# Weights beside x of the first group, DVE's late bias for units 0 to 3, two residuals on POOL, and group 14 stored by units

### Which function is being tuned?

```python
def _L0_cond_ref(x, u, v, b, W, fc_bias):
    inch = x.shape[-1]                                        # 256
    r = v.shape[-1]                                           # 16
    z1 = jnp.einsum('bfi,bir->bfr', x, v[:, 0]) / inch
    z = jnp.einsum('bfr,bor->bfo', z1, u[:, 0]) / r
    y = jnp.einsum('bfi,oi->bfo', x, W) + fc_bias + z + b
    return jax.nn.gelu(y, approximate=False)
# u and v are both the side input, b is cond_1024
x = x + _L0_cond_ref(x, side, side, cond_1024[:, None, :], L0_cond_W, L0_cond_fc_bias)
```

### Which lines change?

The host puts each half of the weights behind the matching half of x of group 0, and both come in one transfer each; the side inputs v and u of the first four groups come in one transfer per group, and x of groups 2 and 3 in one each. Units 2 and 3 lose their seed and get the bias from DVE like units 0 and 1. The gelu of units 2 and 3 writes to a buffer in SBUF, and POOL adds their residual. Five matmuls on zeros come at the start where there were seven. Group 14 is stored by units.

```diff
-LATE_BIAS = 2
+LATE_BIAS = 4
+WARM_UPS = 5
+BY_POOL = (2, 3)
+WHOLE = G - 2
+def x_at(g, c):
+    return c * (BANK + (D if g == 0 else 0))
+def side_at(g):
+    return X_LEN + (C * D if g == 0 else 0)
+def pieces(g):
+    if g >= EARLY:
+        return {"all": (0, IN_LEN)}
+    side = {"side": (side_at(g), V_LEN + U_LEN)}
+    if g < 2:
+        return {"x0": (0, side_at(g) // C), "x1": (side_at(g) // C, side_at(g) // C), **side}
+    return {"x": (0, X_LEN), **side}
...
+        def wait_added(engine, u):
+            if u in BY_POOL:
+                engine.wait_ge(added_by_pool, u - BY_POOL[0] + 1)
+            else:
+                engine.wait_ge(added, u + 1 - (len(BY_POOL) if u > BY_POOL[0] else 0))
...
             for g, piece in ((0, "x0"), (0, "x1"), (1, "x0")):
                 load_piece(g, piece)
             sp.dma_start(cond_fc[:, :], bias_in).then_inc(bias_landed, 16)
-            for g, piece in ((1, "x1"), (0, "v"), (1, "v")):
+            for g, piece in ((1, "x1"), (2, "x"), (0, "side"), (1, "side"), (3, "x"), (2, "side"), (3, "side")):
                 load_piece(g, piece)
-            for g in (2, 3):
-                load_piece(g, "x0")
-                load_piece(g, "x1")
-            for piece in ("u", "v"):
-                for g in ((0, 1) if piece == "u" else (2, 3)):
-                    load_piece(g, piece)
-            for g in (2, 3):
-                load_piece(g, "u")
...
-            for g in range(G - AHEAD, LAST):
+            for g in range(G - AHEAD, WHOLE):
                 store(g)
-            for u in range(2 * LAST, UNITS):
+            for u in range(2 * WHOLE, UNITS):
                 unit, lo, hi = unit_of(u)
                 at = unit % 2 * BANK
-                sp.wait_ge(added, u + 1)
-                sp.dma_start(out[LAST, :, at + lo:at + hi], x_unit(unit, lo, hi)).then_inc(part_stored, 16)
+                wait_added(sp, u)
+                sp.dma_start(out[unit // C, :, at + lo:at + hi], x_unit(unit, lo, hi)).then_inc(part_stored, 16)
... POOL
             for k in range(K):
+                if k == 2:
+                    pool.wait_ge(added_by_pool, len(BY_POOL))
                 pool.wait_ge(z_ready, k + 1)
...
+                if k == 1:
+                    pool.wait_ge(z_crossed, 4)
+                    for n, u in enumerate(BY_POOL):
+                        pool.wait_ge(gelu_done, u + 1)
+                        nc.gpsimd.tensor_tensor(x_unit(u), h[n][:, :], x_unit(u), ALU.add).then_inc(added_by_pool, 1)
... ScalarE
-            for c in range(C):
-                act.dma_start(w_raw[:, c, :], wT[:, c, :]).then_inc(w_landed[c], 16)
...
             def seed(u):
-                if u >= BANKS:
-                    act.wait_ge(added, u - BANKS + 1)
+                if u - BANKS in BY_POOL:
+                    act.wait_ge(gelu_done, u - BANKS + 1)
+                elif u >= BANKS:
+                    wait_added(act, u - BANKS)
                 else:
-                    act.wait_ge(opened, BANKS)
+                    act.wait_ge(opened, WARM_UPS)
                     act.wait_ge(bias_ready, 1)
                 nc.scalar.copy(by_sample(y_of(u)), bias_of(u)).then_inc(seeded, 1)
...
-                nc.scalar.activation(y_of(u), y_of(u), ACT.Gelu).then_inc(gelu_done, 1)
+                to = h[BY_POOL.index(u)][:, :] if u in BY_POOL else y_of(u)
+                nc.scalar.activation(to, y_of(u), ACT.Gelu).then_inc(gelu_done, 1)
...
             split_x_unit(2)
             split_x_unit(3)
-            seed(2)
-            seed(3)
             split_x_unit(4)
             split_x_unit(5)
... DVE
                 if k == 0:
                     for u in range(LATE_BIAS):
                         add_bias(u)
-                for n in range(2):
-                    add_residual(4 * k + n)
+                for u in (4 * k, 4 * k + 1):
+                    add_residual(u)
                 if 2 * k + 4 < G:
                     split_x(2 * k + 4)
-                for n in range(2, 4):
-                    add_residual(4 * k + n)
+                for u in (4 * k + 2, 4 * k + 3):
+                    if u not in BY_POOL:
+                        add_residual(u)
... TensorE
             def finish(k):
-                for g in (2 * k, 2 * k + 1):
-                    if g < EARLY:
-                        pe.wait_ge(landed[g]["u"], 16)
                 pe.wait_ge(z_crossed, 2 * (k + 1))
...
-            for n in range(BANKS):
+            for n in range(BANKS - WARM_UPS, BANKS):
                 nc.tensor.matmul(py[n][:, :], zeros[:, 0:P], zeros[:, :], start=True, stop=True).then_inc(opened, 1)
```

More of the change, by code:

```diff
@@ L23 @@
 IN_LEN = X_LEN + V_LEN + U_LEN
-PIECES = {"x0": (0, BANK), "x1": (BANK, BANK), "v": (X_LEN, V_LEN), "u": (X_LEN + V_LEN, U_LEN)}
 EARLY = 4
@@ L42, in unit_of, with low_rank_layer @@
     return UNITS - 2, (u - UNITS + 2) * BANK // 2, (u - UNITS + 3) * BANK // 2
-def low_rank_layer(nc, packed, wT, bias_in, out):
+def low_rank_layer(nc, first, packed, bias_in, out):
     with ExitStack() as ctx:
@@ L54, in sem @@
             return ctx.enter_context(nc.semaphore(name))
-        raw = [sb(f"raw{g}", [P, IN_LEN], F32) for g in range(G)]
-        w_raw = sb("w_raw", [P, C, D], F32)
+        raw = [sb(f"raw{g}", [P, side_at(g) + V_LEN + U_LEN], F32) for g in range(G)]
         w_hi = sb("w_hi", [P, C, D], F32R)
@@ L67, in low_rank_layer @@
         parity = sb("parity", [P, 2], F32)
+        h = [sb(f"h{u}", [P, BANK], F32) for u in BY_POOL]
         mask = sb("mask", [P, 2, 2, F], F32)
@@ L73, in low_rank_layer @@
         py = [psum(f"py{s}", [P, BANK]) for s in range(BANKS)]
-        landed = [{piece: sem(f"landed_{piece}_{g}") for piece in (PIECES if g < EARLY else ("all",))}
-                  for g in range(G)]
-        w_landed = [sem(f"w_landed{c}") for c in range(C)]
+        landed = [{piece: sem(f"landed_{piece}_{g}") for piece in pieces(g)} for g in range(G)]
         bias_landed = sem("bias_landed")
@@ L100, in low_rank_layer @@
         added = sem("added")
+        added_by_pool = sem("added_by_pool")
         def x_of(g):
@@ L105, in x_unit, with w_raw @@
         def x_unit(u, lo=0, hi=BANK):
-            return raw[u // 2][:, u % 2 * BANK + lo:u % 2 * BANK + hi]
+            at = x_at(u // 2, u % 2)
+            return raw[u // 2][:, at + lo:at + hi]
+        def w_raw(c, lo=0, hi=D):
+            at = x_at(0, c) + BANK
+            return raw[0][:, at + lo:at + hi]
         def v_of(g, c, pair):
-            at = X_LEN + (c * PAIRS + pair) * PR
+            at = side_at(g) + (c * PAIRS + pair) * PR
             return raw[g][:, at:at + PR]
         def u_of(k, tile, layer):
-            at = X_LEN + V_LEN + layer % 2 * P
+            at = side_at(2 * k + layer // 2) + V_LEN + layer % 2 * P
             return raw[2 * k + layer // 2][PR * tile:PR * (tile + 1), at:at + P]
@@ L135, in load_piece @@
             def load_piece(g, piece):
-                at, n = PIECES[piece]
-                sp.dma_start(raw[g][:, at:at + n], packed[g, :, at:at + n]).then_inc(landed[g][piece], 16)
+                at, n = pieces(g)[piece]
+                source = packed[g - 1, :, at:at + n] if g else first[:, at:at + n]
+                sp.dma_start(raw[g][:, at:at + n], source).then_inc(landed[g][piece], 16)
             def store(g):
-                sp.wait_ge(added, 2 * (g + 1))
-                sp.dma_start(out[g], x_of(g)).then_inc(stored[g % 2], 16)
+                wait_added(sp, 2 * g + 1)
+                if g == 0:
+                    sp.dma_start(out[0].rearrange("p (c n) -> p c n", c=C),
+                                 raw[0][:, 0:side_at(0)].rearrange("p (c n) -> p c n", c=C)[:, :, 0:BANK]) \
+                        .then_inc(stored[0], 16)
+                else:
+                    sp.dma_start(out[g], x_of(g)).then_inc(stored[g % 2], 16)
             for g, piece in ((0, "x0"), (0, "x1"), (1, "x0")):
@@ L145, in _ @@
             sp.dma_start(cond_fc[:, :], bias_in).then_inc(bias_landed, 16)
-            for g, piece in ((1, "x1"), (0, "v"), (1, "v")):
+            for g, piece in ((1, "x1"), (2, "x"), (0, "side"), (1, "side"), (3, "x"), (2, "side"), (3, "side")):
                 load_piece(g, piece)
-            for g in (2, 3):
-                load_piece(g, "x0")
-                load_piece(g, "x1")
-            for piece in ("u", "v"):
-                for g in ((0, 1) if piece == "u" else (2, 3)):
-                    load_piece(g, piece)
-            for g in (2, 3):
-                load_piece(g, "u")
             for g in range(EARLY, G):
-                sp.dma_start(raw[g][:, :], packed[g]).then_inc(landed[g]["all"], 16)
+                load_piece(g, "all")
                 if g >= AHEAD:
                     store(g - AHEAD)
-            for g in range(G - AHEAD, LAST):
+            for g in range(G - AHEAD, WHOLE):
                 store(g)
-            for u in range(2 * LAST, UNITS):
+            for u in range(2 * WHOLE, UNITS):
```

(36 more changed lines are left out.)

### What did one profiled run look like?

The page is one execution under the profiler, slowest core; times in us unless marked ns, Lnnn a source line. Parts: engine busy times, 40 slices in busy tenths (PEclk is TensorE's granted clock), DMA queues, the critical chain, the costliest instruction groups (busy, mean ns, idle before and its releaser), DMA issues.

```text
span 72.4 us, 1760 instructions
## 1 busy us (share of the span) xinstructions
PE 67.0 (92%) x715; PEld 50.3 (70%) x715; DVE 46.4 (64%) x70; ACT 51.1 (71%) x88; POOL 8.9 (12%) x24
## 2 busy tenths in 40 slices
PE   3999899999999999999999999999999999999900
PEld 1316486778768887778687886888788868878800
DVE  3229771839995589375965399258937596574830
ACT  0758999056997899189937996589928992775520
POOL 3004100840004000400022000400040002200000
PEclk9999999999999999999999999999999999999999
DMA  0999999999999999999999899727060707037494
GB/s 0 227 392 371 377 368 397 421 404 424 413 399 421 409 425 418 413 435 402 336 360 309 347 343 370 286 79 276 34 256 0 285 14 290 0 161 290 186 383 140
DMA packets 7063, 21.47 MB, mean 297 GB/s; under 512 B 784, under 2 KB 2448, under 8 KB 7056
## 3 DMA queue, kind: packets, MB, share of 16 engines
q1 hardware_dynamic: 6768, 21.11, 76.1%
q10 hardware_dynamic: 288, 0.26, 1.0%
HBM read 12.98 MB, written 8.39 MB: 295 GB/s over the span
## 4 chain that ended last, share of the span: by engine, by line
PE 84%; DMA 6%; SPq 2%; ACT 2%; issue 1%; DVE 1%; ACTq 0%
PE py L340 60%; PE py L412 12%; PE pz L395 11%; DMA raw<-packed 6%; SPq L137 2%; ACT py L219 1%; ACT x_hi L206 1%; SPq L145 1%; DVE raw L294 1%; ACT py L226 1%; ACTq L218 0%
## 5 line engine op out<-in xcount | busy, mean ns | idle before, releaser
L294 DVE TENSOR_TENSOR raw<-py,raw 128x512 f32<-128x512 f32 (+1 forms) x33 | 20.8, 669 | 9.1 <-ACT py L226 9.0
L340 PE MATMUL py<-x_hi,w_hi 128*128 128x512 f32 (+1 forms) x64 | 26.2, 410 | 0.4 <-ACT py L219 0.4
L226 ACT ACTIVATE py<-py 128x512 f32<-128x512 f32 (+1 forms) x33 | 17.5, 559 | 10.5 <-PE py L412 8.8
L340 PE MATMUL py<-x_lo,w_hi 128*128 128x512 f32 (+1 forms) x64 | 24.8, 387 | 0.0
L340 PE MATMUL py<-x_hi,w_lo 128*128 128x512 f32 (+1 forms) x64 | 24.5, 383 | 0.0
L275 DVE TENSOR_TENSOR x_lo<-raw,x_hi 128x1024 fp32r<-128x1024 f32 x12 | 14.6, 1220 | 5.5 <-ACT x_hi L211 5.5
L219 ACT COPY py<-bias 128x512 f32<-128x512 f32 (+1 forms) x31 | 16.7, 571 | 1.8 <-DVE raw L294 1.8
L340 PEld LDWEIGHTS py<-x_hi,w_hi 128*128 128x128 f32 x64 | 12.0, 188 | 4.6 <-ACT py L219 1.0
L211 ACT CAST x_hi<-raw 128x1024 fp32r<-128x1024 f32 x12 | 12.5, 1043 | 2.5 <-DMA raw<-packed 2.5
L340 PEld LDWEIGHTS py<-x_hi,w_lo 128*128 128x128 f32 x64 | 12.0, 188 | 2.7 <-issue 0.2
L340 PEld LDWEIGHTS py<-x_lo,w_hi 128*128 128x128 f32 x64 | 12.0, 188 | 2.1
(11 more groups left out here) (18 smaller groups left out, 9.2 us busy)
## 6 DMA issues: line engine op xcount, KB each, us to landing
raw<-packed SPq DMA_DIRECT2D x12, 768.0 KB, 8.4
outT<-raw SPq DMA_DIRECT2D x15, 512.0 KB, 5.1
raw<-packed SPq DMA_DIRECT2D x8, 256.0 KB, 4.5
raw<-packed SPq DMA_DIRECT2D x8, 128.0 KB, 4.8
w_raw<-wT ACTq DMA_DIRECT2D x2, 128.0 KB, 3.9
outT<-raw SPq DMA_DIRECT2D x1, 256.0 KB, 2.4
outT<-raw SPq DMA_DIRECT2D x2, 128.0 KB, 2.4
cond_fc<-bias_in SPq DMA_DIRECT2D x1, 129.0 KB, 4.2
```

The costliest lines, as they stand in the source:

```text
L226: nc.scalar.activation(y_of(u), y_of(u), ACT.Gelu).then_inc(gelu_done, 1)
L294: nc.vector.tensor_tensor(x, y_of(u), x, ALU.add).then_inc(added, 1)
L340: return nc.tensor.matmul(y_of(u), w[:, c, o * P:(o + 1) * P], x[g % XR][:, c * BANK + lo:c * BANK + hi], start=u < LATE_BIAS and (n, c) = ...
```

### What were the times without the change?

| | before |
|---|---|
| time, median of 3 (lowest to highest) | 74.5 us (74.22 to 74.73) |
| profiled execution, its own time | 74.39 us |
| its span | 72.4 us |
| PE busy | 67.0 us (92%) |
| ACT busy | 51.1 us (71%) |
| DVE busy | 46.4 us (64%) |
| POOL busy | 8.9 us (12%) |
| share of the span on the chain that ended last | PE 84%, DMA 6%, SPq 2%, ACT 2%, issue 1%, DVE 1% |
| DMA, mean over the span | 297 GB/s, 21.47 MB |

### Did it help?

Change in run time: +2.8%.

| | before | after |
|---|---|---|
| time, median (lowest to highest), 6 runs each | 74.52 us (74.11 to 74.73) | 76.84 us (75.97 to 78.34) |
| profiled execution: time, span | 74.39, 72.4 us | 76.91, 75.2 us |
| PE / DVE / ACT / POOL busy | 67.0 / 46.4 / 51.1 / 8.9 us | 69.0 / 46.2 / 50.2 / 12.6 us |
| start of the first rank step | 11.21 us | 13.45 us |
| start of the last addition on DVE | 69.18 us | 72.44 us |

The change made the kernel slower: ratio 1.028, 95% interval 1.0231 to 1.033 (disturbed executions are left out of the ratio, so it is not quite that of the two medians). 74.8 us was forecast, 73.9 to 75.6.

A forecast was written before the change was run, and what follows sets the result against it. TensorE was taken to bound the kernel, almost without a gap from 8.27 us to the end. Start -0.8, stall +1.2 and end -0.1 summed to +0.3 us, so 74.8 us, range 73.9 to 75.6.

The forecast's parts named there:

- The start: Units 0 to 2: without unit 2's seed and with weights landing earlier, TensorE gets ahead by about 0.8 us together.
- the rival that was named: Fewer warm-ups and an idle gap keep TensorE slow into unit 2: another 1 us, 75.8 us; slower by over 1%: 0.24.
- The earlier landing: Unit 0: both weight halves come in front of the queue with x, shortening a 0.67 us wait; estimated gain 0.3 us.
- Unit 2 was to need x alone, and no seed: Unit 2 opened after ScalarE's seed at 8.27 us, with TensorE free about 0.5 us earlier; now only x is needed.
- The stall ahead of unit 7: Two more DVE biases push residual, seed and unit 7 back by 1.30 us; nearly all becomes a stall, 1.2 us.
- The end: Last stores: group 14's 512 KB store, cut in units, leaves earlier, so the last landings come about 0.1 us sooner.

### Why was the prediction wrong?

The main cause of the loss, 2.3 us by the medians and 2.1 us by the ratio, is two costs of about 1 us each. Five warm-up matmuls in place of seven leave TensorE at half pace (512 columns every 0.43 us, and not every 0.23 us) through the first units: with two warm-ups more the changed kernel took 75.42 us in place of 76.84, and with two fewer and nothing else the kernel before took 75.45 us in place of 74.25. By the ratios to the kernel before on the same chip that is 1.1 us (1.0134 for 1.028) and 0.8 us (1.0114, 1.0032 to 1.0196). And DVE's bias for four units holds back unit 7: with the seeds of units 2 and 3 put back alone the kernel took 75.28 us. A loss of 1.02 us between the first rank step (TensorE's first low-rank product, behind units 0 to 3) and the last addition on DVE stood in each profile that had the late bias and in none that lacked it. (By the ratio, 1.0119, the seeds give back 1.2 us, but in that profile full pace also came earlier.) With both costs taken away, and the row pitch below, the ratio to the kernel before was 1.0039 (0.9993 to 1.0084).

**The start, forecast as 0.8 us earlier: this is the step that failed.** TensorE came to the first rank step 2.24 us later, at 13.45 us in place of 11.21. The sum counted the seed that was removed and an earlier landing, and took the pace of the matmuls as given. With five warm-ups TensorE worked from 1.26 to 3.57 us, then had nothing until the weights at 4.48 us. From there to unit 1 it took 2.80 us (4.48 to 7.28 us) in place of 1.53 (4.43 to 5.96 us), and from unit 1 to unit 2 3.32 us (7.28 to 10.60 us) in place of 2.31 (5.96 to 8.27 us): the whole loss at the start lies in these two units. Matmuls 0.23 us apart began only at 10.60 us. The seed, once gone, could save nothing: TensorE was not free for unit 2 before 10 us. With five warm-ups full pace showed at 8.32 to 10.60 us in four profiles, with seven by 4.24 to 7.24 us in four, each of another kernel. The Trainium skill, "TensorE: Matmul & The Clock Gate", Part 1, has the number of slow matmuls at the start differ from run to run of one kernel; that fits the spread here, but no kernel here was profiled twice to show it.

**This was the rival that was named, with a wrong price.** The prediction said that with two warm-ups fewer and a gap before the first weights TensorE might stay at half pace through unit 1 and into unit 2, which would add 1 us: 75.8 us. The mechanism held. The 1 us is not far from what two warm-ups are worth alone: in the kernel before 0.8 us by the ratio, 1.2 us by the medians, 1.61 us at the rank step of the profile. But it was added to a sum that kept the 0.8 us of gain, and at half pace neither part of that gain was had. The start was then 0.2 us later by the forecast; it was 2.24 us later in this profile, and 1.20 and 1.29 us in the profiles of two variants of it with five warm-ups (one with the seeds back, one with the weights on a second queue). With the stall that the sum already had, the time passed the range.

**The earlier landing, 0.3 us of those 0.8, was wrong by its sign.** The second half of x and weights came at 6.20 us in place of 5.40. The new array has rows 8,192 bytes apart; reading from it, DMA moved 206 to 307 GB/s from 3 to 6 us, where 377 to 398 were moved before. A second queue for the weights did not help (199 to 332 GB/s); 2,048 bytes of padding on each row did (355 to 394 GB/s), and then the first half was there by 4.27 us in place of 4.43 and the second by 5.19 in place of 5.40. The Trainium skill, "DMA: Bandwidth & Descriptors", Latency and other measured facts, reports a fall for row pitches of 2 MiB and more that are powers of two, and its cure by 4 KiB of padding; the traces here show a fall and a cure of that kind at 8 KiB, and not whether the reason is the same. In time this weighed little. The changed kernel took 2.80 us from its first matmul to unit 1, and the kernel before with five warm-ups took 2.79 us with the second half there by 5.24 us; with seven warm-ups the padding was worth 0.24 us at the rank step. The estimate also rested on a wait that was not TensorE's: the 0.67 us before the second half is idle time of the weight loads, which overlap the matmuls, and the matmuls of the kernel before show waits of 0.15 us for the first weights and 0.36 us for the seed, and none for the second half. At full pace, with the longer rows, unit 1 began 0.20 us sooner (5.76 for 5.96 us), and there the first matmul had begun 0.19 us sooner (4.24 for 4.43 us).

**Unit 2 was to need x alone, and no seed.** That was right as a dependence, but x of group 1 came later as well: its second half at 8.41 us in place of 7.11. What this costs at full pace without the seed no run shows: the one profile of the change at full pace had the seeds back, and TensorE waited 1.74 us there for the seed of unit 2, which stands behind that half in ScalarE's order. Why the half is late was not settled.

**The stall ahead of unit 7, forecast as 1.2 us, was there with 1.02 us.** Four biases, then residual, seed, unit 7, as the prediction had it. The two further biases cost less than the 1.30 us that two had taken: the first residual began 2.40 us after the first bias (18.30 to 20.70 us) where it had begun 1.34 us after it (16.06 to 17.40 us), 1.06 us more.

**The end, forecast as 0.1 us sooner, gave 0.45 us:** from the end of the last addition to the end of the span 2.34 us in place of 2.80. With the stores of group 14 by units it was 2.29 to 2.61 us in all six profiles that had it, and 2.83 us in the one other that had not. No run put these stores back alone.

### What carries over to other kernels?

Before shortening a row of warm-up matmuls, price it as half pace for every matmul up to full pace, and take out of the sum each gain that needs TensorE to be free sooner. How much of it is the gap behind the warm-ups and how much their number was not separated here: with seven the gap was 0.15 us at most, and two of the four profiles still had half pace until 7 us. A wait in a row of weight loads is not yet a wait of the matmuls, which they overlap; look for it in the matmuls' own rows. Where a bank's reuse has no slack, work put ahead of it on the engine that frees it is paid for in full; count from the release to the reuse before adding to it. When arrays are joined on the host, look at the row pitch that comes out: here rows 8,192 bytes apart brought the second half 0.8 us later than before (6.20 for 5.40 us), and rows 10,240 bytes apart 0.2 us sooner (5.19 us).

### What did the runs show of the hardware?

- The granted clock read 1.00 in stretches where 512-column matmuls came 0.43 us apart and in those where they came 0.23 us apart. The spacing shows the pace; the column did not.
- The same seven warm-ups were followed by full pace from 4.24 us in one profile and by slow passes until about 7 us in another, and TensorE shows no wait behind them in either.
- From 3 to 6 us, with the first transfers reading rows 8,192 bytes apart in HBM, DMA moved 191 to 332 GB/s beside busy DMA engines (share 0.66 to 1.05) in four profiles; with rows 10,240 bytes apart and the same transfers it moved 355 to 409 GB/s in two.
